# Mask of the second attention layer: applied to keys, values and ones columns in the first stage instead of as products in the scores

## The diff under test

The mask is no longer added to the scores. In the first stage, the key of each masked context row is replaced by the mean of the kept keys of its batch (so that it can't be the maximum of its scores), and its row of the values and of the ones columns is set to zero, so that it adds nothing to the output or to the row sum. If no key is kept, values and ones stay, which gives the mean of all values. The 64 mask products of the second layer (L1469), `mask_row`, `one_row` and VectorE's instructions for them go; a spare tile `beyond_vbd` of the same size keeps the addresses behind it.

```diff
-            sp.dma_start(mask_u8[:, :], I["mask"]...(a=1)).then_inc(ld["bias"], 16)    
             sp.dma_start(ctxT[:, :, :], ...).then_inc(ld["ctx"], 16)
+            sp.dma_start(mask_u8[:, :], I["mask"]...broadcast_to([P, B * M]))\
+                .then_inc(ld["ctx"], 16)

 # VectorE, first stage
-            ch.done(dve.memset(mask_row[:, :, :], 0.0))
-            ch.link(dve.memset(one_row[:, :], 0.0))
-            ch.link(dve.memset(one_row[0:1, :], 1.0))
-            assert ch.n == 6
+            assert ch.n == DVE_CONSTANTS
+            dve.wait_ge(ld["ctx"], 32)
+            flat = lambda a: a[:, :, :].rearrange("p b m -> p (b m)")
+            ch.link(dve.tensor_copy(flat(keep), mask_u8[:, :]))
+            ch.link(dve.tensor_reduce(kept[:, :], keep[:, :, :], AX.X, ALU.add))
+            ch.done(dve.tensor_scalar(flat(leave), flat(keep), -1.0, 1.0, ALU.mult, ALU.add))
+            ch.link(dve.tensor_scalar(per_kept[:, :], kept[:, :], 1.0, None, ALU.max))
+            ch.done(dve.reciprocal(per_kept[:, :], per_kept[:, :]))
+            ch.done(dve.tensor_scalar(none_kept[:, :], kept[:, :], 0.5, None, ALU.is_lt))
             dve.wait_ge(ld["const"], 48)
+            ch.link(dve.tensor_tensor(keep_on_rows[:, :, :], keep[0:M], bcast(ident[0:M, 0:M], 1, B), ALU.mult))
+            ch.link(dve.tensor_reduce(v_keep[:, :], keep_on_rows[:, :, :], AX.X, ALU.add))
+            ch.link(dve.tensor_tensor(v_keep[:, :], v_keep[:, :], none_kept[0:M], ALU.max))
+            ch.done(dve.tensor_copy(v_keep_b[:, :], v_keep[:, :]))
...
-                        ins = dve.tensor_scalar(kT[:, n, hf], src, HD ** -0.5, None, ALU.mult)
+                        ins = dve.scalar_tensor_tensor(out=kT[:, n, hf], in0=src, scalar=HD ** -0.5, in1=flat(keep), op0=ALU.mult, op1=ALU.mult)
...
+            dve.wait_ge(kp["k_used"], 4)
+            by_batch = kT[:, 1].rearrange("p h (b m) -> p h b m", b=B)
+            ch.link(dve.tensor_reduce(k_mean[:, :, :], by_batch, AX.X, ALU.add))
+            ch.link(dve.tensor_tensor(k_mean[:, :, :], k_mean[:, :, :], bcast(per_kept[:, :], 1, 2), ALU.mult))
+            ch.link(dve.tensor_tensor(k_fill[:, :, :, :], bcast(k_mean[:, :, :], 3, M), bcast(leave[:, :, :], 1, 2), ALU.mult))
+            ch.link(dve.tensor_tensor(by_batch, by_batch, k_fill[:, :, :, :], ALU.add))
+            both_parts = lambda a: a[:, 1].rearrange("p h n -> p (h n)")
+            split(both_parts(kT_hi), both_parts(kT_lo), both_parts(kT)).then_inc(kp["kT_ready"], 1)
...
+            dve.wait_ge(kp["b_ready"], 1)
+            for j in range(PT):
+                r = ROWS[j]
+                dst = vbd[0:r, 1, :, j, 0, :].rearrange("p b (s c) -> p b s c", c=SLOT)[:, :, :, HD]
+                on_rows = ps[0:r, 0, j * B:(j + 1) * B]
+                ch.done(dve.tensor_tensor(dst, bcast(on_rows, 2, NH_MAX), bcast(head_mask[0:r, j, :], 1, B), ALU.mult))
...
-            dve.wait_ge(ld["bias"], 48)
-            ch.link(dve.tensor_copy(mask_f[:, :], mask_u8[:, :]))
-            for b in range(B):
-                src = bcast(mask_f[:, b * M:(b + 1) * M], 1, HPB)
-                dst = mask_row[0:1, b].rearrange("p (h m) -> p h m", m=M)
-                ch.link(dve.tensor_scalar(dst, src, -1.0, BIG, ALU.add, ALU.mult))

 # GpSimd
-            pool.wait_ge(kp["kT_ready"], 2)
+            pool.wait_ge(kp["kT_ready"], 1)

 # ScalarE: the casts of the second layer's values take a factor
+            act.wait_ge(dve_done, VALUES_KEPT)
+                return act.activation(v3[:, g, part], ps[0:M, V_BANK[g], 0:D], ACT.Copy, scale=v_keep[:, g - B:g - B + 1])

 # TensorE
-            pe.wait_ge(ld["ctx"], 16)
+            pe.wait_ge(ld["ctx"], 32)
...
+            pe.wait_ge(dve_done, VALUES_KEPT)
+            for j in range(PT):
+                ins = pe.matmul(ps[0:ROWS[j], 0, j * B:(j + 1) * B], spread[:, j * P:j * P + ROWS[j]], v_keep_b[:, :], start=True, stop=True)
+            ins.then_inc(kp["b_ready"], 1)
...
-                        ins = three(ps[:, bank, 0:SB], ..., rhs[0], rhs[1], True, n == 0)
-                        if n == 1:
-                            ins = pe.matmul(ps[:, bank, 0:SB], one_row[:, :], mask_row[:, b], start=False, stop=True)
+                        ins = three(ps[:, bank, 0:SB], ..., rhs[0], rhs[1], True, True)
```

More of the change, by code:

```diff
@@ L60 @@
 PIECES = 4
+BEYOND_VBD = 372
+DVE_CONSTANTS = 3
+VALUES_KEPT = 13
 HIGH_AT = (6, 9, 12)
@@ L185, in build @@
         v3 = sb("v3", [M, 2 * B, 3, D], BF16, prep)
-        mask_u8 = sb("mask_u8", [1, B * M], U8, prep)
-        mask_f = sb("mask_f", [1, B * M], F32, prep)
+        mask_u8 = sb("mask_u8", [P, B * M], U8, prep)
+        keep = sb("keep", [P, B, M], F32, prep)
+        leave = sb("leave", [P, B, M], F32, prep)
+        keep_on_rows = sb("keep_on_rows", [M, B, M], F32, prep)
+        kept = sb("kept", [P, B], F32, prep)
+        per_kept = sb("per_kept", [P, B], F32, prep)
+        none_kept = sb("none_kept", [P, B], F32, prep)
+        v_keep = sb("v_keep", [M, B], F32, prep)
+        v_keep_b = sb("v_keep_b", [M, B], BF16, prep)
+        k_mean = sb("k_mean", [P, 2, B], F32, prep)
+        k_fill = sb("k_fill", [P, 2, B, M], F32, prep)
         prep.close()
@@ L384, in _ @@
             sp.dma_start(ctxT[:, :, :], I["ctxT"].rearrange("(k p) m -> p k m", p=CP)).then_inc(ld["ctx"], 16)
+            sp.dma_start(mask_u8[:, :], I["mask"].rearrange("b m -> (b m)").rearrange("(a n) -> a n", a=1).broadcast_to([P, B * M]))\
+                .then_inc(ld["ctx"], 16)
             for n in range(2):
@@ L1072, in _, with value_part @@
                 .then_inc(kp["spread"], 1)
+            act.wait_ge(dve_done, VALUES_KEPT)
+            def value_part(g, part):
+                if g < B:
+                    return act.activation(v3[:, g, part], ps[0:M, V_BANK[g], 0:D], ACT.Copy)
+                return act.activation(v3[:, g, part], ps[0:M, V_BANK[g], 0:D], ACT.Copy, scale=v_keep[:, g - B:g - B + 1])
             for g in range(2 * B):
                 act.wait_ge(kp["v_ready"], g + 1)
-                act.activation(v3[:, g, 0], ps[0:M, V_BANK[g], 0:D], ACT.Copy).then_inc(kp["cast"], 1)
+                value_part(g, 0).then_inc(kp["cast"], 1)
             act.wait_ge(ld["q"], 64)
@@ L1081, in _ @@
                     act.wait_ge(kp["rest"], 2 * B * (part - 1) + g + 1)
-                    act.activation(v3[:, g, part], ps[0:M, V_BANK[g], 0:D], ACT.Copy)\
-                        .then_inc(kp["cast"] if part == 1 else kp["v3_ready"], 1)
-            act.wait_ge(ld["bias"], 48)
+                    value_part(g, part).then_inc(kp["cast"] if part == 1 else kp["v3_ready"], 1)
+            act.wait_ge(ld["bias"], 32)
             act.activation(tanh_g[:, :], gates[:, :], ACT.Tanh).then_inc(tanh_ready, 1)
@@ L1466, in scores @@
                         rhs = [k[:, n, b, bank * SB:(bank + 1) * SB] for k in (kbd_hi, kbd_lo)]
-                        ins = three(ps[:, bank, 0:SB], q_hi[:, t // 2 % 2, h, c], q_lo[:, t // 2 % 2, h, c], rhs[0], rhs[1], True, n == 0)
-                        if n == 1:
-                            ins = pe.matmul(ps[:, bank, 0:SB], one_row[:, :], mask_row[:, b], start=False, stop=True)
+                        ins = three(ps[:, bank, 0:SB], q_hi[:, t // 2 % 2, h, c], q_lo[:, t // 2 % 2, h, c], rhs[0], rhs[1], True, True)
                     ins.then_inc(s["scores"], 1)
```

22 lines of the change are left out of this document (10 added, 12 removed).

## The program it belongs to

```python
# x: (2, 1024, 256), ctx_768: (2, 77, 192), mask: (2, 77) bool
x = x + tanh(g_xattn[0]) * L0_xattn(layernorm(x), ctx_768)        # no mask, then a two-layer MLP
x = x + tanh(g_ffn[0])   * L0_ffn(layernorm(x))                   # fp4-quantised gate/up/down
x = x + tanh(g_xattn[1]) * L1_xattn(layernorm(x), ctx_768, mask)
x = x + tanh(g_ffn[1])   * L1_ffn(layernorm(x))                   # 8 experts, top 2

def L1_xattn(x, context, context_mask):
    # q = x @ Wq, k = context @ Wk, v = context @ Wv, 16 heads of 16
    scores = einsum('bhid,bhjd->bhij', q, k) * scale
    scores = where(context_mask[:, None, None, :], scores, -finfo.max)
    out = einsum('bhij,bhjd->bhid', softmax(scores), v)
    return out @ Wo
```

## Baseline

| | us |
|---|---|
| median of 3 runs | 735.27 |
| the three runs | 735.27, 737.32, 731.88 |
| the profiled execution | 734.02 |
| its span, first to last instruction | 732.3 |
| PE busy in the span | 597.2 (82%) |
| DVE busy | 526.8 (72%) |
| ACT busy | 350.5 (48%) |
| POOL busy | 264.9 (36%) |
| mean granted clock of TensorE, as a share of full speed | 0.897 |

### Profiler output for the unedited kernel

One profiled execution on the slowest core, in us unless ns is written; L12 is line 12 of the kernel. 1 busy time (PEld: TensorE's weight loads), 2 busy tenths in 40 slices (PEclk: granted clock), 3 DMA queues, 4 the chain that ended last, 5 costly groups with the idle time before them and its releaser, 6 DMA issues.

```text
span 732.3 us, 15736 instructions
## 1 busy us (share of the span) xinstructions
PE 597.2 (82%) x5619; PEld 525.8 (72%) x5619; DVE 526.8 (72%) x1098; ACT 350.5 (48%) x872; POOL 264.9 (36%) x279
## 2 busy tenths in 40 slices
PE   6569999899246899999965999997923999999950
PEld 4269899799133788888854999986622899999940
DVE  7577988488986799999862888886568445554537
ACT  3636776432144544444433676654430555555520
POOL 3667777500200000000010667777002355555420
PEclk9579999999755999999986999999865999999995
DMA  8100000210000000000005000000570122222229
GB/s 233 61 5 2 3 2 3 66 55 1 0 0 0 1 1 1 2 1 1 1 0 172 3 2 3 2 2 2 191 270 18 56 80 79 75 81 74 73 74 307
DMA packets 27589, 36.67 MB, mean 50 GB/s; under 512 B 4014, under 2 KB 22255, under 8 KB 27388
## 3 DMA queue, kind: packets, MB, share of 16 engines
q1 hardware_dynamic: 23772, 25.46, 10.8%
q0 software_dynamic: 3744, 10.23, 4.5%
HBM read 26.37 MB, written 9.31 MB: 49 GB/s over the span
## 4 chain that ended last, share of the span: by engine, by line
PE 36%; DVE 21%; issue 4%; DMA 3%; SPq 2%; ACT 2%; POOL 0%; POOLq 0%; DVEq 0%; ACTq 0%
PE ps L1387 9%; PE ps L1388 8%; PE ps L1389 8%; PE ps L1500 3%; PE ps L1790 2%; PE ps L1485 2%; DVE fhs L687 2%; DVE fh L745 2%; DVE x_sb L923 2%; DVE fha L696 1%; DVE fh L697 1%; DMA el_w<-in_L_ffn_W_dram 1%; PE ps L1469 1%; DVE fha L695 1%; PE ps L1767 1%
## 5 line engine op out<-in xcount | busy, mean ns | idle before, releaser
L953 POOL TENSOR_TENSOR rstd<-mv,eps_col 128x4 f32<-128x4 f32 (+3 forms) x9 | 1.8, 205 | 257.8 <-DVE mv L480 257.8
L990 POOL TENSOR_TENSOR p_lo<-prob,p_hi 128x616 f16<-128x616 f32 x64 | 87.1, 1361 | 4.0
L984 POOL CAST p_hi<-prob 128x616 f16<-128x616 f32 x64 | 44.5, 696 | 52.4 <-ACT prob L1135 52.2
L1143 ACT ACTIVATE pT<-ps 128x512 f32<-128x512 f32 (+1 forms) x96 | 46.9, 523 | 29.7 <-PE ps L1485 29.2
L469 DVE CAST ehT_hi<-ehid 128x512 fp32r<-128x512 f32 x39 | 16.7, 427 | 61.2 <-ACT ehid L1364 61.2
L1050 POOL DMA_INDIRECT y_rows<-rn,dst_row x39 | 38.7, 991 | 57.3 <-DVE rn L904 57.3
L1046 POOL DMA_INDIRECT rn<-x_rows,src_row x39 | 38.6, 989 | 57.1 <-DVE dst_row L871 45.5
L1135 ACT ACTIVATE prob<-prob 128x616 f32<-128x616 f32 x64 | 45.9, 717 | 26.9 <-DVE prob L577 26.9
L577 DVE TENSOR_TENSOR prob<-ps,smax 128x308 f32<-128x308 f32 x128 | 55.3, 473 | 2.2
L572 DVE TENSOR_REDUCE smax<-ps 128x8 f32<-128x616 f32 x64 | 50.5, 789 | 1.1 <-PE ps L1469 0.8
L1350 ACT ACTIVATE eh<-ps 128x512 f32<-128x512 f32 x39 | 23.3, 597 | 56.0 <-PE ps L1389 56.0
(11 more groups left out here) (288 smaller groups left out, 2023.9 us busy)
## 6 DMA issues: line engine op xcount, KB each, us to landing
el_w<-in_L_ffn_W_dram SPq DMA_DIRECT2D x16, 512.0 KB, 8.1
eh_w<-y_rows SPq DMA_DIRECT2D x16, 256.0 KB, 5.9
x_sb<-in_x_dram SPq DMA_DIRECT2D x4, 512.0 KB, 7.8
x_rows<-rn SPq DMA_DIRECT2D x4, 512.0 KB, 9.7
out_dram<-x_sb SPq DMA_DIRECT2D x16, 128.0 KB, 3.7
stage<-in_L_xattn_W_dram SPq DMA_DIRECT2D x2, 512.0 KB, 3.7
eb<-in_L_ffn_b_dram SPq DMA_DIRECT2D x1, 1024.0 KB, 9.5
w<-in_L_ffn_w_down_dram SPq DMA_DIRECT2D x1, 704.0 KB, 7.7
```

The source lines that it names most:

```text
L984: pool.tensor_copy(p_hi[:, t % 2, c], prob[:, t % 2, c]).then_inc(s["hi"], 1)
L990: pool.tensor_tensor(p_lo[:, t % 2, c], prob[:, t % 2, c], p_hi[:, t % 2, c], ALU.subtract).then_inc(s["lo"], 1)
L1143: act.activation(dst, ps[:, 4 + g % 2, 0:(c[g + 1] - c[g]) * P // 2], ACT.Copy).then_inc(s["pev"], 1)
```

## On the chip

Faster: a run takes 0.83% less time than it did.

The kernel takes 728.09 us (median of 20 runs, 726.51 to 732.37) against 734.21 us for the kernel before (20 runs beside it, 731.75 to 738.22): a ratio of 0.9917, 95% interval 0.9901 to 0.9934, so 6.1 us or 0.83% less (4.8 to 7.3 us). The profiled execution took 727.02 us with a span of 725.3; before it was 734.02 and 732.3.

The account below looks back on a forecast made before the run. TensorE's instruction stream was taken to bound the second attention layer, VectorE's list the first stage. The layer's -7.4 us and the stage's +2.3 us sum to -5.1 us, set against 735.27 us: 730.2 us, range 726.0 to 734.5.

Parts of the forecast that it names:

- The layer: Second attention layer: without mask products, steps with a query lose 0.57 us, others 0.43 (o_low late), start 0.5; 7.4 us gained.
- the rival in which TensorE stays the bound: Second attention layer: o_low never late, layer gains 8.5 us, first stage costs 0.9 us; 727.7 us, chance 0.22.
- SyncE's slot: First stage: issuing the mask's DMA ahead of the key weights delays the first keys by 0.43 us, bounds 0 and 0.9.
- The kept-keys list: First stage, VectorE: four linked instructions behind the constants, kept keys as a column, add 1.08 us, bounds 0.4 and 1.5.
- the head columns: First stage, VectorE: ten head columns have half the elements and the same count; no change in time.
- The second layer's keys: First stage: VectorE's longer list up to GpSimd's start takes 3.52 us instead of 1.97, 1.55 more, bounds 0.8 and 2.2.
- The start of the first layer: End of first stage: ScalarE's start moves from 31.32 to 33.6, GpSimd last by little; 2.3 us, bounds 0.4 and 3.7.
- the 31.7 to 35.0 that the prediction allowed: Sign on the first stage: ending outside 31.7 to 35.0 would show the prediction wrong.
- The sum: Whole kernel: -7.4 + 2.3 = -5.1 us, giving 730.2 us, -0.7%.
- The residual: Rival, second attention layer: the residual becomes late and hides two products; 4.5 us gained, 733.1 us, chance 0.09.
- The clock in the body: Rival, second attention layer: new gaps lower TensorE's clock at its start, 2.7 us lost; 732.9 us, chance 0.12.
- The dear small instructions: Rival, first stage: VectorE's 18 small instructions cost 0.78 us each, stage costs 12.3 us; 740.2 us, chance 0.05.

Follow-up runs that it names:

- olow_between: Changed kernel with the second layer's o_low moved on VectorE between the two subtractions of the second half of the softmax shift: 726.03 us, ratio 0.9873.
- no_broadcast: Changed kernel without the mask's load, `keep` set to 1 by a memset, which leaves the mask out: 727.64 us, ratio 0.9896.
- stage_and_products: Changed kernel with the 64 mask products put back (adding a row of zeros), so the new first stage alone: 736.51 us, ratio 1.0012.
- keys_first: Changed kernel with the second layer's keys made ahead of the first's and the remainder `wq_lo` moved from VectorE to GpSimd: 736.61 us, ratio 1.0024.
- before_again: The kernel before, unedited, profiled a second time: 737.77 us.
- wo_on_vector: Changed kernel with o_low moved between two subtractions, plus the remainder `wo_lo` given from GpSimd to VectorE ahead of its third block: 725.28 us, ratio 0.9856.

## Looking back

### Why the prediction was right

The forecast was 730.2 us, -0.7%, within 1%; measured are 728.09 us and -0.83%, against a before that ran 1.06 us below the median the prediction was set against. The difference of -5.1 us lies inside the interval of -4.8 to -7.3. (The range that follows from the bounds is 727.2 to 733.2, not 727.3 to 733.1; the range given is wider and nothing hangs on it.) By its steps:

- **The layer: -7.4 forecast, -7.16 measured.** Steps with a query 6.58 us as forecast, steps without 5.85 against 5.82. From the first value products of the layer to the fourteenth lie 13 steps, six with a query and seven without; they lose 6.04 us and were worth 6.43 in the forecast (6 x 0.57 + 7 x 0.43), and the start with the remaining step lost 1.13 (411.88 - 390.90 against 411.75 - 391.90) for 0.93 (0.5 + 0.43). olow_between shows the reason given, o_low as the new late one, to be right: without it the layer gains 8.69 us, near the 8.5 of the rival in which TensorE stays the bound.
- **SyncE's slot: 0.43 forecast, 1.2 measured.** This is the term that was mis-sized. The issue did cost its slot (the key weights' issue went from 1.24 to 1.72, 0.48 us), but the keys start at 5.03 before and 6.29 after, outside the bound of 0.9. Over all profiles with the old queue they start at 4.93 to 5.45 (four), with the new one at 6.13 to 6.52 (seven). no_broadcast puts the load's price at 1.0 us of the stage: here the transfer in front cost about twice its slot.
- **The kept-keys list: 1.08 forecast, 0.96 measured** (6.74 to 7.70), and the head columns saved 0.15 us on top. **The second layer's keys: +1.55 forecast, +1.35 measured** (16.17 to 19.49 against 14.21 to 16.18). Rows of 2 and 4 elements are 156 and 161 ns. The rule of the Trainium skill that the prediction weighed (VectorE: DVE Perf Modes, fixed extra latency of SBUF-source operations) gives 159 and 161, and the trace agrees; the linear fit of two rows gave the same.
- **The start of the first layer: +2.3 forecast, +2.52 measured**, released by GpSimd as forecast. GpSimd starts 3.31 us later, where 3.06 were forecast: the error of the slot and those of the two lists offset each other in part, which is luck. VectorE's blocks end at 32.44, not at 33.3, so GpSimd is the last by 1.3 us and not by little. The forecast holds for executions like the first profile of before; stage_and_products, with its start at 35.83, lies outside the 31.7 to 35.0 that the prediction allowed, as another chain ends the stage there.
- **The sum.** -7.16 + 2.52 = -4.64, while the two profiled spans differ by 7.0 and the medians by 6.1. The rest lies in code that neither kernel changes: from ScalarE's start to the weights of the feed-forward the profiles differ by 0.67 us (109.71 before, 109.04 after), from there to the barrier before the second layer by 0.85 (249.87 and 249.02), behind the layer by 0.8. The three profiles of before alone range from 108.77 to 109.86 and from 248.95 to 249.99 over the first two stretches, and from 213.4 to 215.0 behind the layer. So each part is of the size of the spread, and why the median fell by 6.1 and not by 4.6 us stays open. -4.64 lies just outside the interval, so that -5.1 lies inside it is in part luck.
- **Rivals.** The residual did not become late: in the steps shown the value products follow the scores without a gap (430.54 to 430.68). The clock in the body stayed at 1.00; in the layer's first 20 us it is 0.50 and then 0.88 after, 0.50 and 0.87 before. The dear small instructions didn't come: the ten ones products take 0.80 us together. But their mechanism, VectorE slowed beside GpSimd, is real, as keys_first shows: the mask's cast, 0.78 us beside `wo_lo` in the earlier trace rows, takes 0.22 us in before_again, where GpSimd was done (33.98). On the keys' path it was absent because GpSimd is idle while the keys are made.

### What to carry to other kernels

Where an engine is busy for all of a stretch, removing an instruction is worth its pitch times its count only until the next loop closes: add up that loop from the rows first, and look whether its late member can be moved up within its list, as one line here gave the remaining 1.5 us. A transfer put in front of the loads that a stage starts with can cost more than its slot in the queue, here twice as much. Work that is split between VectorE and GpSimd is not to be priced by rows in which the other was idle.

### What was not expected of the hardware

VectorE and GpSimd slow each other where both read SBUF: in keys_first VectorE's tensor-tensor of 616 elements went from 0.80 to 1.82 us, its cast of 6 elements from 0.08 to 0.40 us, its cast of 154 from 0.24 to 0.93 us, GpSimd's spread from 1.21 to 1.78 us, while the operation from PSUM stayed at 0.37 us. The Trainium skill (GPSIMD Engine Reference, section on specifications) says that the two share their SBUF interfaces, with contention for VectorE's instructions in a two-port mode or with two SBUF inputs. The trace agrees for those with two SBUF inputs; whether the casts ran in a two-port mode no run here shows. The kernel before has the effect too: VectorE's `wq_lo` takes 1.48 us (17.65) beside a spread of GpSimd that takes 1.66 us (18.55) instead of 1.21. The same 512 elements of `wo_lo` took VectorE 0.67 us in wo_on_vector, where the spread beside them paid, with 1.72 us.

The same value products of the first stage take 1.03 or 1.91 us for four, from one execution to the next of the same kernel, at a granted clock that reads 1.00 in both: in this stretch the reading is not to be taken for the clock, and the length of a row that stands elsewhere at 0.50 and at 1.00 tells more.
